# The causal mask of the score tiles, added by VectorE in PSUM instead of by TensorE products

**Profile.** One profiled execution on the slowest core, in us unless ns is written; L12 is line 12 of the kernel. 1 busy time (PEld: TensorE's weight loads), 2 busy tenths in 40 slices (PEclk: granted clock), 3 DMA queues, 4 the chain that ended last, 5 costly groups with the idle time before them and its releaser, 6 DMA issues.

```text
span 1575.0 us, 23196 instructions
## 1 busy us (share of the span) xinstructions
PE 1381.4 (88%) x7536; PEld 1126.6 (72%) x7536; DVE 1266.3 (80%) x2367; ACT 1048.7 (67%) x2417; POOL 1150.8 (73%) x628
## 2 busy tenths in 40 slices
PE   5546899999999999999999999985679998998996
PEld 2114778888888888888888788864457676676784
DVE  6888788989888889888898898887558487596575
ACT  2777567777767777766777776764358577486484
POOL 2557589888889988889988889997586276366273
PEclk8767899999999999999999999997789999999998
DMA  6476645676865776765667666564442022211111
GB/s 213 144 264 225 194 115 152 174 182 160 226 152 127 181 194 167 202 163 138 176 175 208 168 164 166 119 198 96 123 143 72 30 93 74 82 47 61 35 67 61
DMA packets 130313, 225.50 MB, mean 143 GB/s; under 512 B 11704, under 2 KB 61376, under 8 KB 128656
## 3 DMA queue, kind: packets, MB, share of 16 engines
q1 hardware_dynamic: 88720, 156.90, 31.3%
q0 software_dynamic: 9792, 35.66, 14.0%
q10 hardware_dynamic: 31680, 31.46, 6.2%
HBM read 145.99 MB, written 77.99 MB: 142 GB/s over the span
## 4 chain that ended last, share of the span: by engine, by line
PE 36%; DVE 21%; issue 14%; POOL 13%; ACT 9%; DMA 6%; ACTq 0%; SPq 0%; POOLq 0%; DVEq 0%
POOL act_buf L2030 8%; PE banks L619 8%; PE banks L621 7%; PE banks L620 7%; DMA x_lo<-scratch_xs 4%; DVE negmax L1174 3%; PE banks L803 3%; DVE state L1234 3%; PE banks L248 2%; DVE prob L1188 2%; PE banks L809 2%; PE banks L1576 2%; PE banks L1578 1%; PE banks L1577 1%; DVE qT_lo L1164 1%
## 5 line engine op out<-in xcount | busy, mean ns | idle before, releaser
L1361 POOL TENSOR_TENSOR state<-state,Cn 128x1024 f32<-128x1024 f32 x100 | 241.2, 2412 | 69.3 <-DVE state L1234 68.8
L2030 POOL TENSOR_TENSOR act_buf<-act_buf,wb 128x512 f32<-128x512 f32 x128 | 165.5, 1294 | 168.1 <-ACT act_buf L1936 166.0
L1336 POOL TENSOR_TENSOR state<-dtu_sb,Bn 128x1024 f32<-128x1024 f32 x103 | 247.3, 2402 | 10.3 <-DMA Bn<-scratch_bc 7.8
L1234 DVE TENSOR_TENSOR_SCAN state<-banks,state 128x512 f32<-128x512 f32 x206 | 250.3, 1215 | 2.1 <-ACT banks L1047 0.8
L1047 ACT ACTIVATE banks<-dt_sb,negA 128x512 f32<-128x512 f32 x256 | 177.0, 691 | 63.4 <-DVE state L1234 51.1
L2095 DVE TENSOR_TENSOR hid_lo<-banks,hid_hi 128x512 fp32r<-128x512 f32 x136 | 93.8, 689 | 59.5 <-ACT hid_hi L1948 57.7
L2105 DVE TENSOR_TENSOR banks<-banks,act_buf 128x512 f32<-128x512 f32 x136 | 94.4, 694 | 51.2 <-POOL act_buf L2030 27.4
L619 PE MATMUL banks<-x_hi,w_hi 128*128 128x512 f32 x256 | 110.6, 432 | 22.5 <-DVE qT_lo L1164 14.3
L1948 ACT CAST hid_hi<-banks 128x512 fp32r<-128x512 f32 x136 | 79.2, 583 | 60.3 <-DVE banks L2105 47.2
L1366 POOL TENSOR_TENSOR y_sb<-y_sb,state 128x1024 f32<-128x1024 f32 x48 | 115.3, 2402 | 3.8
L1174 DVE TENSOR_REDUCE negmax<-banks 128x2 f32<-128x512 f32 (+3 forms) x128 | 104.2, 814 | 16.9 <-PE banks L841 16.4
(11 more groups left out here) (239 smaller groups left out, 4739.6 us busy)
## 6 DMA issues: line engine op xcount, KB each, us to landing
scratch_y<-state POOLq DMA_DIRECT2D x52, 512.0 KB, 5.8
Cn<-scratch_bc SPq DMA_DIRECT2D x64, 256.0 KB, 3.3
Bn<-scratch_bc SPq DMA_DIRECT2D x64, 256.0 KB, 4.0
scratch_acc<-acc_sb SPq DMA_DIRECT2D x64, 256.0 KB, 2.1
wb<-scratch_wT SPq DMA_DIRECT2D x64, 256.0 KB, 3.2
x_hi<-scratch_xs ACTq DMA_DIRECT2D x30, 512.0 KB, 6.5
x_lo<-scratch_xs ACTq DMA_DIRECT2D x30, 512.0 KB, 9.4
acc_sb<-scratch_acc SPq DMA_DIRECT2D x48, 256.0 KB, 3.0
```

The lines of the kernel that those rows point to most:

```text
L1234: nc.vector.tensor_tensor_scan(row, dA[:, :], row, 0.0, ALU.mult, ALU.add) \
L1336: nc.gpsimd.tensor_tensor(ring(k), dtu[:, 2 * h:2 * h + 2, :], Bn[:, state % NB, :].unsqueeze(1).broadcast_to([P, 2, T]), ALU.mult).then_i ...
L1361: nc.gpsimd.tensor_tensor(to, ring(k), Cn[:, state % NB, :].unsqueeze(1).broadcast_to([P, 2, T]), ALU.mult).then_inc(S["gated"], 1)
L2030: nc.gpsimd.tensor_tensor(act_[:, N % 3, :], act_[:, N % 3, :], wb[:, E % 3, :], ALU.mult) \
```

**Starting point.**

| | before |
|---|---|
| median of 3 runs | 1579.11 us (1575.82 to 1583.71) |
| the profiled execution's own time | 1576.8 us |
| its span | 1575.0 us |
| busy share of the span: PE, DVE, ACT, POOL | 88%, 80%, 67%, 73% |
| granted clock of TensorE, mean | 0.945 |
| mask products (L841) | 256, median 229 ns, first at 167.3 us, last at 1066.8 us |
| maxima (L1174) | 128, 104.2 us busy, mean 814 ns |

**Reference program.**

```python
q = q.reshape(B, S, H // 2, 2, D)        # 8 pairs of heads, D = 128, S = 512
causal = jnp.tril(jnp.ones((S, S), bool))
neg = jnp.finfo(jnp.float32).min

def attn_map(qi, ki):
    s = jnp.einsum('bqhd,bkhd->bhqk', qi, ki) * scale
    s = jnp.where(causal, s, neg)
    return jax.nn.softmax(s, axis=-1)
p1 = attn_map(q[:, :, :, 0], k[:, :, :, 0])
p2 = attn_map(q[:, :, :, 1], k[:, :, :, 1])
p = p1 - lam * p2
o = jnp.einsum('bhqk,bkhe->bqhe', p, v)
...
```

**Change tried.** TensorE's two mask products a unit go, and the last of the three score products closes the accumulation. VectorE, after the scores are done, adds the mask (broadcast over the two maps, in bf16) to the diagonal tile of both maps in PSUM, 128 x 2 x 128 elements, and signals a new semaphore; the maximum waits for it.

```diff
@@ scores(u)
             for m in range(2):
-                three(psS[:, u % 2, m, 0:wd], qT, kT, lambda a: a[:, it % 2, 2 * h + m, qt * P:wd],
-                      lambda a: a[:, it % 2, m, 0:wd], True, False)
-            for m in range(2):
-                mm = nc.tensor.matmul(psS[:, u % 2, m, qt * P:wd], s["identb"][:, :], s["maskb"][:, :],
-                                      start=False, stop=True)
+                mm = three(psS[:, u % 2, m, 0:wd], qT, kT, lambda a: a[:, it % 2, 2 * h + m, qt * P:wd],
+                           lambda a: a[:, it % 2, m, 0:wd], True, True)
             mm.then_inc(S["scores_done"], 1)
@@ row_max(u)
             dve.wait_ge(S["scores_done"], u + 1)
+            diagonal = psS[:, u % 2, :, width(u) - P:width(u)]
+            nc.vector.tensor_tensor(diagonal, diagonal, s["maskb"][:, :].unsqueeze(1).broadcast_to([P, 2, P]),
+                                    ALU.add).then_inc(S["masked"], 1)
+            dve.wait_ge(S["masked"], u + 1)
             nc.vector.reduce_max(negmax[:, u % 2, :], psS[:, u % 2, :, 0:width(u)], AX.X, negate=True) \
                 .then_inc(S["max_done"], 1)
```

More of the change, by code:

```diff
@@ L604, in attend_and_scan @@
              "stage_hi", "stage_raw", "stage_lo", "vb_loaded", "vb_hi", "vb_lo", "xa_hi", "xa_lo", "xb_hi", "xb_lo",
-             "proj_done", "proj_hi", "proj_lo", "scores_done", "max_done", "exp_done", "comb_step", "probs_done",
+             "proj_done", "proj_hi", "proj_lo", "scores_done", "masked", "max_done", "exp_done", "comb_step", "probs_done",
              "pt_done", "pt_hi", "pt_lo", "pv_done", "sq_done", "var_done", "var_step", "ln_done", "guess_done",
```

**After the run.** Slower: a run takes 1.6% more time than it did.

| | before | after |
|---|---|---|
| median | 1577.46 us of 4 runs (1575.12 to 1583.71) | 1602.18 us of 4 runs (1599.89 to 1606.57) |
| ratio to before | 1 | 1.0162 (95% interval 1.0127 to 1.0197) |
| the profiled execution's own time, span | 1576.8 us, 1575.0 us | 1603.02 us, 1601.2 us |
| start of the first and of the last maximum | 168.2 to 1068.4 us | 167.9 to 1095.8 us |
| VectorE busy, whole span | 1266.3 us | 1316.3 us |

The change cost 25 us (1577.46 x 0.0162 = 25.6 us; the spans differ by 26.2 us). All of it lies in the attention rounds: from the start of the first maximum to that of the last it is 900.2 us before and 927.9 us after, and from the last maximum to the end 506.6 us and 505.4 us.

A forecast was written before the change was run, and what follows sets the result against it. The prediction took TensorE and VectorE, both nearly full in the attention rounds, as the bound. Two fifths of the addition's 58 us, 23 us net of TensorE's gain, on top of the time before gave 1602 us, range 1574 to 1634 us.

The forecast's parts named there:

- The price of the addition: VectorE in the attention rounds, between scores and maximum: 416 ns plus some 0.04 us wait a unit, 58 us over 128 units.
- two fifths of 58 us: Attention rounds: the share of the addition's 58 us expected to show, 23 us net of what TensorE gets back.
- what TensorE gets back: TensorE's stream in the attention rounds: removed mask products free 0.09 us a pair, 12 us over 64 rounds at most.
- VectorE's waits behind ScalarE's half of a projection: VectorE's 1.6 us a round are partly these waits, as 25.3 us before qT_lo; they shrink when VectorE comes later.
- 13.6 of 14.1 us a round: VectorE's busy time in an attention round after the change, leaving little room for waits in both directions.
- its way to the faster side: Attention rounds: VectorE's waits absorb the whole addition, only 12 us of removed products count, 1567 us; faster by over 0.5%: 0.07.
- a stream that sets the round: Attention rounds, faster case: TensorE, busy 194.0 of 200 us, alone sets the round, so removing products gives 12 us.

**Why the prediction was right, and where one of its terms was not.**

The main cause, shown: the 128 additions took 53.7 us of VectorE's time in rounds where it was already busy for 178 of every 200 us, and about half of that lengthened the rounds. With TensorE's mask products put back and the additions kept the kernel took 1605.63 us (ratio 1.0201, 1.0162 to 1.0241); with neither products nor additions, 1577.0 us (1.0003, 0.9987 to 1.002). So by the medians the additions cost 25 us without the products and 28 us with them. With an equal addition moved behind the combined probabilities, off the way from the scores to the exponentials in its own unit, and the products kept, it took 1606.54 us (1.0193): the two places cost the same.

The price of the addition. The prediction took 416 ns from a subtraction of that size and 0.04 us for the wait between the addition and the maximum, 58 us in all. Measured were 419 ns, and 4.4 us of idle time before 128 maxima, 0.034 us each: 58.1 us. (The two rows that it reads the 0.04 us from give 0.03 us.) The Trainium skill, "VectorE: DVE Perf Modes", section on the TRN2 errata, gives (N + 151) / 0.96 ns for an fp32 `tensor_tensor`, which as an estimate is 424 ns for N = 256. The trace agrees with it within 5 ns. VectorE's busy time rose by 50.0 us (1266.3 to 1316.3 us), less than the 53.7 us of the additions, in part because successive independent instructions overlap: in the changed kernel a qT_lo ran from 610.88 us for 0.74 us, and the addition behind it started at 611.53 us.

How much of it lands. The prediction said that two fifths of 58 us would show, net of what TensorE gets back. It was 25.6 us, 0.44 of it. Most of the rest went where it was expected to go, into VectorE's waits behind ScalarE's half of a projection or of the transposed probabilities: for the low half of q (qT_lo) they shrank from 25.3 to 19.8 us, of k (kT_lo) from 26.1 to 17.4 us, and of the probabilities (pT_lo of full width) from 10.0 to 3.9 us. On the other side TensorE's waits for VectorE rose by 28.2 us (before the scores 12.5 to 36.2 us, before the projections 14.3 to 18.8 us), and the stretch of the rounds, from the first maximum to the last, by 27.7 us. GpSimd's wait for VectorE's scan rose as well, from 68.8 to 86.8 us, and no run separates through which of these waits the delay passes. The prediction put VectorE after the change at 13.6 of 14.1 us a round; its own terms (14.1 less 1.6 idle, plus 0.91) give 13.4. The share of two fifths was a judgement from how full the engines were; the runs show that it is no constant. Relieving VectorE of 43 us of busy time in the kernel before (a maximum over the diagonal 128 keys alone, which also shortens the way to the exponentials) gave back 13 us, 0.3 for each; the first addition added 50.0 us of busy time and cost 25.6 us, 0.5; a second one added 51.8 us and cost 43 us, 0.8.

The term that failed is what TensorE gets back. The prediction counted up to 12 us for the products that go (0.09 us a pair, 128 pairs), netted it within its 23 us, and let its way to the faster side rest on it: 1567 us if VectorE's waits took up the whole addition. Without products and without additions the kernel took 1577.0 us: the products were worth nothing, and with nothing gained from them even perfect absorption of the additions would have ended at 1577 us, not at 1567 us. That 1602 us was met within 1 us is luck in this: 23 us net of 12 us given back means some 35 us for the addition alone, where 25 us were measured and nothing was given back, and the two misses cancelled.

The step behind it was to read 194 busy us of 200 as a stream that sets the round. TensorE waited for VectorE in those rounds, and part of the room that came free went into longer waits: without products 18.7 us before the projections in place of 14.3 us, and 15.5 us before the scores in place of 12.5 us. The Trainium skill, "Perfetto Trace Analysis", section Identifying the Most-Contended Engine, says that matmul busy share is not a good measure of how close TensorE is to its roofline. No run here measures the distance to the roofline. What the runs add is that the busy share did not tell the worth of TensorE's work either: TensorE was busy for 194 us of 200, yet 12 us less of its work did not move the time, while 43 us less of VectorE's work moved it by 13 us.

The clock takes another part, and the prediction left it out. Without the mask products the granted clock averaged 0.9825 from 250 to 1050 us against 0.9975 with them, some 10 to 12 us of TensorE at full speed. At one projection, some 600 us into the kernel, TensorE waited 2.01 us in place of 1.67 us, and its products then started every 0.43 us (1.2 GHz) in place of 0.23 us (2.4 GHz) until 603.4 us. The Trainium skill, "TensorE: Matmul & The Clock Gate", section What's actually happening, puts it that the throttled state is the default and that activity releases it, which fits the fall behind a wait here. The length of the wait does not decide it alone: one of 2.15 us in the same kernel was followed by full speed, and one of 1.86 us in the kernel before by a granted clock of 0.66 over 5 us. The clock was lower without the products in each of the three pairs of kernels (0.9825 to 0.9975, 0.98 to 0.9875 with the additions, 0.9875 to 0.9975 with the narrow maximum). But it was 0.98 too with every product in place and the addition behind the probabilities, so that the second of these differences is no larger than what moving the addition makes. That the lower clock is what ate the products' worth fits by size, but no run held the clock fixed, so that the split between it and the waits for VectorE stays open. Nor does the clock look like the main cause of the loss: with products and additions both, the lower clock cost 10 us of TensorE at full speed over the 800 us (0.9875) against 2 us before, and with the change 16 us (0.98); the kernel with both was 28 us slower than before by the medians, and no faster than with the change.

**What to carry to other kernels.**

Where two engines are each busy for about nine tenths of a round and wait for each other, work moved from one to the other is priced by what the receiver has left, and the share that shows grows as the receiver fills: here 0.3 for work taken away from VectorE, 0.5 for the first addition, 0.8 for a second. Don't credit the giver with the time its instructions took: leave them out in one run first, which here showed a gain of nothing (1577.0 us in place of 1577.46 us). And don't take the largest new wait for the cost: ScalarE's wait for the maxima doubled to 88.5 us with the change, and with an equal addition placed where it did not grow (42.3 us) the kernel was no faster, 1606.54 us against 1605.63 us with the addition ahead of the maxima and the same products.

**What the runs showed of the hardware.**

Leaving out small products of TensorE can bring nothing. A pair of 128x128 bf16 products took 0.09 us of the stream, 12 us in all, and without them the kernel took 1577.0 us in place of 1577.46 us. In each of three pairs of kernels the one without them had a granted clock lower by 0.0075 to 0.015 of full speed. Whether they are worth their time by keeping the clock up is not shown: with the products kept and an addition more for VectorE the clock was as low, 0.98. A wait of 2.01 us was followed by a stretch at 1.2 GHz and a wait of 1.67 us at the same place by none, but one of 2.15 us was followed by none either.
